# Transposes of an MX-quantised projection: TensorE against VectorE squares with transfers within SBUF

### What is the reference?

```python
# attention: windows of 256 tokens, each sees three windows; 16 heads of 64
x1 = layernorm(x + (softmax(q @ k3.T, masked) @ v3) @ Wo.T + bo)
# feed-forward: both operands rounded in blocks of 32 inputs to an FP6 grid
scales = max(max|block| / 7.5, 1e-30)
xd = nearest_on_grid(x1 / scales) * scales          # per token, 32 blocks of 32
wd = nearest_on_grid(weight / scales) * scales
out = layernorm(x1 + xd @ wd.T + bias)
```

### Which lines change?

TensorE's transposes go, with the identity matrix. VectorE transposes each 32 by 32 square where it lies. For the weight the host lays the blocks out (wft) so that this gives the wanted order at once. For a tile of activations sixteen transfers of 32 partitions by 1 KB then regroup the squares within SBUF, from tq back into xd; the halves are made from xd with a reordered view. The PSUM banks of the tile transposes now give the feed-forward product a second pair of banks. The second slot pair without projection is (7, 11), where it was (3, 7).

```diff
@@ -26,7 +26,7 @@
 NRAW = 3
 NEARLY_O, NEARLY_N, NEARLY_X = 5, 3, 2

-O_SLOTS = [s for s in range(2, NT + 2) if s not in (3, 7)]
+O_SLOTS = [s for s in range(2, NT + 2) if s not in (7, 11)]
 O_SLOT = {s: NEARLY_O + i for i, s in enumerate(O_SLOTS[:NT - NEARLY_O])}
 AHEAD_N = NEARLY_N - 2

@@ -161,8 +161,8 @@

     for k in range(16):
         put(("wfa", k), 3 * k + 3, 2.9)
-        put(("wfc", k), 3 * k + 4, 2.1)
-        chunks[3 * k + 5].append(("wt", k))
+        put(("wfc", k), 3 * k + 4, 2.7)
+        put(("wfs", k), 3 * k + 5, 0.7)
     for c in range(1, NC // 2):
         first = made["V", c, 0]
         for h, k in enumerate(lightest(max(first - 5, made["V", c - 1, 19] + 1), first - 1, 2)):
@@ -247,7 +247,8 @@

     xt = dram("xt", [NU * 128, 8 * 256])
     xq = dram("xq", [NT * T, D])
-    wk, wq, wot, wf = [dram(n, [D, D]) for n in ("wk", "wq", "wot", "wf")]
+    wk, wq, wot = [dram(n, [D, D]) for n in ("wk", "wq", "wot")]
+    wft = dram("wft", [16 * 128, 512])
     wvt = dram("wvt", [4 * 128, 8 * 256])
     bqk = dram("bqk", [128, 4 * 8])
     bo, bf = dram("bo", [1, D]), dram("bf", [1, D])
@@ -376,8 +375,9 @@
     pj = [enter(A, f"pj{i}", [128, 512], F32, True) for i in range(2)]
     leave(A)
     B = []
-    pt = [enter(B, f"pt{i}", [128, D], F32, True) for i in range(2)]
-    pff = enter(B, "pff", [128, D], F32, True)
+    pff = [enter(B, "pff1", [128, D], F32, True)]
+    pft = enter(B, "pft", [128, D], F32, True)
+    pff.insert(0, enter(B, "pff0", [128, D], F32, True))
     po = enter(B, "po", [128, D], F32, True)
     leave(B)

@@ -394,7 +394,11 @@

     def ffn_bank(t, a, b):

-        return po[:, 0:256] if t == NT - 1 and a == 768 else pff[:, a:b]
+        return pft[:, 0:256] if t == NT - 1 and a == 768 else pff[t % 2][:, a:b]
+
+    def by_inputs(a):
+
+        return a[:].rearrange("p (a k t) -> p k a t", a=4, k=8)

     def pf_of(n, j):
         return pfa[n % 2] if j == 0 else (pfb, pfc)[j - 1]
@@ -572,18 +580,8 @@
                 ins = e.matmul(bank[:, 0:256], x_lo, w_hi[:, w], start=False, stop=(kc == 7))
             ins.then_inc(s_pj, 1)

-        def transpose_wf(ev):
-            k = ev[1]
-            once(s_const, 48)
-            e.wait_ge(s_wfd, k + 1)
-            bank = bank_free(ev)
-            for i in range(4):
-                ins = e.transpose(bank[:, i * 128:(i + 1) * 128],
-                                  wfr[:, i * 128:(i + 1) * 128], ident[:])
-            ins.then_inc(s_pj, 1)
-
         def project(ev):
-            {"K": project_kq, "Q": project_kq, "V": project_v, "wt": transpose_wf}[ev[0]](ev)
+            {"K": project_kq, "Q": project_kq, "V": project_v}[ev[0]](ev)

         def scores(n):

@@ -680,17 +678,6 @@
             for half in range(2 if n in O_AT else 0):
                 oproj(O_AT[n], half)

-        def transpose_xd(t):
-            e.wait_ge(s_qd, t + 1)
-            if t == 0:
-                e.wait_ge(s_exp, 3 * NB)
-            if t >= 2:
-                e.wait_ge(s_xtl, t - 1)
-            for kc in range(8):
-                w = slice(kc * 128, (kc + 1) * 128)
-                ins = e.transpose(pt[t % 2][:, w], xd[t % 2][:, w], ident[:])
-            ins.then_inc(s_t, 1)
-
         def ffn(t, half):
             if half == 0:
                 e.wait_ge(s_xth, t + 1)
@@ -698,12 +685,11 @@
             if t == 0 and half == 0:
                 e.wait_ge(s_wfin, 32 * 4)
                 e.wait_ge(s_cfree, NB)
-            if t >= 1:
-                e.wait_ge(s_y, 2 * (t - 1) + half + 1)
+                e.wait_ge(s_exp, 3 * NB)
+            if t >= 2:
+                e.wait_ge(s_y, 2 * (t - 2) + half + 1)
             for a, b in PIECES[2 if t == NT - 1 else 1][half]:
                 bank = ffn_bank(t, a, b)
-                if a == 768:
-                    e.wait_ge(s_z, 2 * NT)
                 for kc in range(8):
                     w = slice(kc * D + a, kc * D + b)
                     hi, lo = [x[t % 2][:, kc * 128:(kc + 1) * 128] for x in (xth, xtl)]
@@ -712,13 +698,10 @@
                     ins = e.matmul(bank, lo, wf_hi[:, w], start=False, stop=(kc == 7))
                 ins.then_inc(s_f, 1)

-        transpose_xd(0)
         for s in range(2, NSLOT):
             if s in O_SLOT:
                 oproj(O_SLOT[s], 0)
                 oproj(O_SLOT[s], 1)
-            if s - 1 < NT:
-                transpose_xd(s - 1)
             if s - 2 < NT:
                 ffn(s - 2, 0)
                 ffn(s - 2, 1)
@@ -805,10 +786,14 @@
                 e.wait_ge(s_raw[n % NRAW], 16 * (n // NRAW + 1))
             ident_act(hi, src).then_inc(s_whi, 1)

+        def split_wf(k):
+            if k >= 1:
+                e.wait_ge(s_wfsp, 32 * k)
+            e.wait_ge(s_wft, k + 1)
+            ident_act(wfst[0][:], wfe[:]).then_inc(s_wfh, 1)
+
         def split_chunk(ev):
             hi, lo, bank, bias = chunk_places(ev)
-            if ev[0] == "wt" and ev[1] >= 1:
-                e.wait_ge(s_wfsp, 32 * ev[1])
             if ev == ("K", 0, 0):
                 e.wait_ge(s_small, 48)
             if ev == ("Q", 0, 0):
@@ -916,14 +901,17 @@
             for ev in WEIGHTS[n]:
                 if ev[0] in ("wk", "wq", "wv", "wos"):
                     split_weights(ev)
+                elif ev[0] == "wfs":
+                    split_wf(ev[1])
             if n in N_AT:
                 norm_1(N_AT[n])

         def xt_hi(t):
-            e.wait_ge(s_t, t + 1)
+            e.wait_ge(s_xg[t % 2], 256 * (t // 2 + 1))
             if t >= 2:
                 e.wait_ge(s_f, 2 * (t - 1))
-            ident_act(xth[t % 2][:], pt[t % 2][:]).then_inc(s_xth, 1)
+            ident_act(xth[t % 2][:].rearrange("p (k a t) -> p k a t", k=8, a=4),
+                      by_inputs(xd[t % 2])).then_inc(s_xth, 1)

         xt_hi(0)
         for s in range(2, NSLOT):
@@ -1006,6 +994,12 @@
             e.wait_ge(s_wa, 8 * k + 8)
             e.tensor_tensor(s3(wfr[:]), s3(wfr[:]), spread_to(wfs[:, 16:32], 16),
                             op=ALU.mult).then_inc(s_wfd, 1)
+            e.wait_ge(s_wfd, k + 1)
+            e.transpose(wfe[:], wfr[:]).then_inc(s_wft, 1)
+
+        def split_wf(k):
+            e.wait_ge(s_wfh, k + 1)
+            sub(wfst[1][:], wfe[:], wfst[0][:]).then_inc(s_wfl, 1)

         def mask_probs(n, j):
             g = 3 * n + j
@@ -1099,6 +1093,8 @@
             e.wait_ge(s_qa, 8 * t + 2)
             e.reciprocal(rs, sc).then_inc(s_qa, 1)
             e.wait_ge(s_qa, 8 * t + 3)
+            if t >= 2:
+                e.wait_ge(s_xg[i], 256 * (t // 2))
             e.tensor_tensor(s3(tq[i][:]), s3(z1[t % 4][:]), spread_to(rs, 32),
                             op=ALU.mult).then_inc(s_qa, 1)
             e.wait_ge(s_qa, 8 * t + 4)
@@ -1118,9 +1114,11 @@
             i = t % 2
             e.wait_ge(s_qa, 8 * t + 8)
             if t >= 2:
-                e.wait_ge(s_t, t - 1)
+                e.wait_ge(s_xtl, t - 1)
             e.tensor_tensor(s3(xd[i][:]), s3(tq[i][:]), spread_to(qs[i][:, 32:64], 32),
                             op=ALU.mult).then_inc(s_qd, 1)
+            e.wait_ge(s_qd, t + 1)
+            e.transpose(tq[i][:], xd[i][:]).then_inc(s_xt, 1)

         e.memset(ones[:], 1.0).then_inc(s_init, 1)
         e.memset(btmp[:], 0.0).then_inc(s_init, 1)
@@ -1202,7 +1202,8 @@
             e.wait_ge(s_xth, t + 1)
             if t >= 2:
                 e.wait_ge(s_f, 2 * (t - 1))
-            sub(xtl[t % 2][:], pt[t % 2][:], xth[t % 2][:]).then_inc(s_xtl, 1)
+            lo, hi = [a[t % 2][:].rearrange("p (k a t) -> p k a t", k=8, a=4) for a in (xtl, xth)]
+            sub(lo, by_inputs(xd[t % 2]), hi).then_inc(s_xtl, 1)

         def last_out(t):

@@ -1307,8 +1308,9 @@
                 [128, 256])).then_inc(s_rope[c % 2], 16)

         def load_wf(k):
-            e.dma_start(out=wfr[:], in_=wf[128 * (k // 2):128 * (k // 2) + 128,
-                        512 * (k % 2):512 * (k % 2) + 512]).then_inc(s_wfr, 16)
+            if k >= 1:
+                e.wait_ge(s_wft, k)
+            e.dma_start(out=wfr[:], in_=wft[128 * k:128 * k + 128, :]).then_inc(s_wfr, 16)

         def next_raw(ev):
             n = RAW_AT[ev]
@@ -1325,12 +1327,9 @@
                 load_rope(ev[1] + 2)

         def spill_wf(k):
-            e.wait_ge(s_lo, PJ["wt", k] + 1)
+            e.wait_ge(s_wfl, k + 1)
             for j in range(2):
-                dst = wf_scr[j].rearrange("p (a o) -> p a o", a=8)[
-                    :, 4 * (k % 2):4 * (k % 2) + 4, 128 * (k // 2):128 * (k // 2) + 128]
-                e.dma_start(out=dst, in_=wfst[j][:].rearrange(
-                    "p (a o) -> p a o", a=4)).then_inc(s_wfsp, 16)
+                e.dma_start(out=wf_scr[j][:, 512 * k:512 * k + 512], in_=wfst[j][:]).then_inc(s_wfsp, 16)
             if k + 1 < 16:
                 load_wf(k + 1)

@@ -1354,6 +1353,16 @@
             w = slice(2 * i * D, 2 * (i + 1) * D)
             for dst, src in zip(halves, scr):
```

(45 more changed lines are left out.)

### What did one profiled run look like?

How to read it: one execution, slowest core, us unless ns; L and a number is a source line. 1 busy time by engine, 2 the same in 40 slices (tenths; PEclk the granted TensorE clock), 3 DMA queues, 4 the chain that set the end, 5 groups by cost and what they waited for, 6 DMA issues and landing times.

```text
span 1220.1 us, 28402 instructions; the slowest of 8 cores (1210.2 to 1220.1 us)
## 1 busy us (share of the span) xinstructions
PE 1190.5 (98%) x10288; PEld 737.5 (60%) x10288; DVE 895.7 (73%) x1396; ACT 718.3 (59%) x1130; POOL 87.4 (7%) x100
## 2 busy tenths in 40 slices
PE   6999999999989999999999999999899999999998
PEld 5757655777746577776557676655455444444444
DVE  5678788778868967887997787656488766655563
ACT  4566676676747756666667667656462535353443
POOL 0000000000000000000000000001010110101000
PEclk9999999999999999999999999999999999999999
DMA  9713444334343622445254332278887554633121
GB/s 276 221 35 84 119 96 102 65 96 101 64 99 79 173 52 56 107 90 117 48 138 109 68 73 58 53 178 231 219 207 187 135 143 107 149 94 70 52 50 72
DMA packets 87386, 136.35 MB, mean 112 GB/s; under 512 B 23632, under 2 KB 57680, under 8 KB 87248
## 3 DMA queue, kind: packets, MB, share of 16 engines
q1 hardware_dynamic: 73424, 84.20, 23.6%
q0 software_dynamic: 13824, 50.34, 21.8%
HBM read 59.02 MB, written 25.17 MB: 69 GB/s over the span
## 4 chain that ended last, share of the span: by engine, by line
PE 88%; DMA 4%; issue 3%; DVE 2%; ACT 2%; SPq 0%; POOL 0%; ACTq 0%; DVEq 0%; POOLq 0%
PE pj L555 10%; PE pj L557 9%; PE pj L556 9%; PE pv L635 8%; PE sps L611 8%; PE pj L570 5%; PE pj L572 5%; PE pj L571 5%; PE pff L710 4%; PE pff L711 4%; PE pff L712 4%; PE po L664 4%; PE po L665 4%; PE po L666 4%; DMA pfa<-pfb 2%
## 5 line engine op out<-in xcount | busy, mean ns | idle before, releaser
L570 PE MATMUL pj<-wv_hi,xs 128*128 128x256 bf16 x592 | 161.6, 273 | 0.4 <-DVE wv_lo L948 0.4
L572 PE MATMUL pj<-wv_hi,xs 128*128 128x256 bf16 x592 | 161.4, 273 | 0.0
L571 PE MATMUL pj<-wv_lo,xs 128*128 128x256 bf16 x592 | 161.3, 273 | 0.0
L836 ACT ACTIVATE pfa<-sps,killb 128x1024 f32<-128x1024 f32 (+3 forms) x88 | 74.8, 879 | 142.2 <-PE sps L611 141.6
L1015 DVE TENSOR_TENSOR pfa<-pfa,mask 128x768 f32<-128x768 f32 x64 | 61.3, 957 | 111.3 <-ACT pfa L836 111.3
L635 PE MATMUL pv<-ph,vt 128*64 128x256 bf16 (+1 forms) x1536 | 113.2, 260 | 8.9 <-DVE cn L1041 8.9
L555 PE MATMUL pj<-xs,wk_hi 128*128 128x512 bf16 x312 | 118.5, 380 | 0.0
L556 PE MATMUL pj<-xs,wk_hi 128*128 128x512 bf16 x312 | 118.2, 379 | 0.0
L557 PE MATMUL pj<-xs,wk_lo 128*128 128x512 bf16 x312 | 118.2, 379 | 0.0
L611 PE MATMUL sps<-qt,kt 64*128 64x256 bf16 (+1 forms) x2304 | 116.4, 252 | 0.0
L1264 POOL DMA_DIRECT2D pfa<-pfb x64 | 55.6, 869 | 823.7 <-DVE pl L948 818.7
(11 more groups left out here) (153 smaller groups left out, 2438.1 us busy)
## 6 DMA issues: line engine op xcount, KB each, us to landing
pfa<-pfb POOLq DMA_DIRECT2D x64, 512.0 KB, 4.6
xst<-xt SPq DMA_DIRECT2D x20, 512.0 KB, 10.2
xr<-xq SPq DMA_DIRECT2D x16, 512.0 KB, 3.9
xr<-bob POOLq DMA_DIRECT2D x16, 512.0 KB, 5.3
z<-bfb POOLq DMA_DIRECT2D x16, 512.0 KB, 6.6
out<-ot SPq DMA_DIRECT2D x15, 512.0 KB, 2.6
raw<-wk SPq DMA_DIRECT2D x8, 512.0 KB, 4.1
raw<-wvt SPq DMA_DIRECT2D x8, 512.0 KB, 4.8
```

The source lines that it names most:

```text
L570: e.matmul(bank[:, 0:256], x_hi, w_hi[:, w], start=(kc == 0), stop=False)
L571: e.matmul(bank[:, 0:256], x_hi, w_lo[:, w], start=False, stop=False)
L572: ins = e.matmul(bank[:, 0:256], x_lo, w_hi[:, w], start=False, stop=(kc == 7))
```

### How long did it take before?

| | before |
|---|---|
| time, median of 3 | 1222.41 us (lowest 1221.17) |
| profiled execution | 1221.68 us, its span 1220.1 us |
| TensorE busy | 1190.5 us (98%) |
| VectorE busy | 895.7 us (73%) |
| ScalarE busy | 718.3 us (59%) |
| chain that ended last | TensorE 88%, DMA 4%, issue 3%, VectorE 2%, ScalarE 2% |
| VectorE busy in 60 to 900 us | 652.5 of 840 us |
| VectorE busy in 1100 to 1120 us | 11.4 of 20 us |
| TensorE not busy in 60 to 900 us | 13.5 us |
| store of an output tile, issue to landing | 2.6 us |
| granted TensorE clock | 0.995 to 0.996 on all cores |

### Faster or slower?

The edit cost 0.92% of the run time.

The kernel is slower: 1233.91 us (median; lowest 1230.74), against 1221.79 us for the kernel before, run beside it. The ratio is 1.0092, 95% interval 1.0078 to 1.0107. That is 12 us more where 16 us less were forecast. One of the four executions of each kernel was far slower (1386 and 1414 us, the first with one die's cores at a lower granted clock); it counts in the medians and is left out of the ratio. The profiled execution has a span of 1229.1 us on its slowest core.

What follows compares the result with a forecast made beforehand. The prediction took TensorE to bound the kernel: 1222.4 us less 20.9 us of transposes plus 3.7 us of waits gave 1205 us, with 1206 us likeliest after small attention delays; range 1198 to 1217 us.

Steps and rivals of the forecast that it cites:

- TensorE sets the pace, and 13.9 + 7 us of transposes leave it: TensorE, busy 98% of the span where the change acts, loses tile transposes of 13.9 us and weight transposes of some 7 us.
- A square transpose costs VectorE as much as another pass, and the weight blocks fit into its idle time: On VectorE a weight block takes 0.69 us, a tile about 1.2 us; most of 11 us added in attention fits.
- For VectorE's work of slot 15, a short one, TensorE waits about 2 us: In slot 15, without projection, VectorE needs 12.4 us against TensorE's 10.4 us, so TensorE waits about 2 us.
- Sixteen transfers at 0.53 us of issue take 8.4 us, and only the last tile pays: The last tile's transfers take 8.4 us, some 2.6 us more to land; its operand comes 1.7 us late for TensorE.
- The strongest way to no gain: issues at 1 us each, and VectorE's passes in the way of the attention rounds, 1224 us: VectorE passes delay splitting in attention rounds; sixteen 1 us issues lose about 1.2 us a tile: 1224 us; no separate chance.

### Why was the prediction wrong?

The change was slower, 1233.9 against 1221.8 us (ratio 1.0092, 1.0078 to 1.0107), where 1206 us and a range up to 1217 us were forecast. The main cause is the issuing of sixteen transfers a tile on the SyncE queue: 13 us a tile, one behind the other, in the path of the next tile. With four transfers a tile, which moved the same bytes in the same 1 KB pieces behind the same VectorE transposes but left out the crossing of partitions, the kernel took 1206.3 us (ratio 0.9876): 26 us hang on the number of transfers. A slot below is one tile's share of every engine's list: a long one has an output projection and a feed-forward product on TensorE (20.7 us), a short one only the product (10.4 us).

Step by step:

- *TensorE sets the pace, and 13.9 + 7 us of transposes leave it.* Right in kind. Its busy time fell from 1190.5 to 1173.5 us, 17.0 of the 20.9 us, with more matmuls at the lower clock. But TensorE set the pace no longer: its share of the chain of waits fell from 88% to 62%. With only the weight transposes moved to VectorE the kernel took 1215.1 us, ratio 0.9954: 5.6 us, somewhat under the 7 us said.
- *A square transpose costs VectorE as much as another pass, and the weight blocks fit into its idle time.* Right: 711 ns a block and 1246 ns a tile, where 0.69 and about 1.2 us were assumed. The Trainium skill ("Vector Engine (DVE) Microarchitecture Reference", section 3.8) says that the transposition is pipelined so that one element a cycle and lane is sustained, and that the array is 32 by 32. The trace agrees: the transposition of 1024 columns takes 1246 ns and an ordinary two-operand pass over them 1226 ns.
- *For VectorE's work of slot 15, a short one, TensorE waits about 2 us.* Near, where the queue is out of the way: with four transfers TensorE's one wait for a low half is 2.6 us. In the change itself it is 7.65 us, since VectorE comes late into that slot.
- *Sixteen transfers at 0.53 us of issue take 8.4 us, and only the last tile pays.* This is the step that failed, twice. The size: it is 0.63 us from issue to issue at the usual pace, 10.0 us a tile in the last slots, and 12.5 to 14.7 us in the others. For the last tile the 1.7 us forecast came out as a wait of 1.62 us, by luck: the issues took 10.0 us in place of 8.4 us, and TensorE had itself lost 7.65 us just before. The place: the regrouping was taken to run beside TensorE's long slots with time to spare, and each tile's time was held against TensorE's slot alone. But ScalarE's list has the root of another tile behind the high half that waits for the landing, and VectorE's scale back of the next tile waits for that root. This closes a loop of 19.5 us a tile. Against a long slot of 20.7 us it goes unseen; at a short one of 10.4 us it falls 9 us behind TensorE, and this is only won back at 1.2 us a long slot. After the second short slot TensorE waits, 1.1 and 4.3 us.
- *The strongest way to no gain: issues at 1 us each, and VectorE's passes in the way of the attention rounds, 1224 us.* This named the right transfers, with 1.2 us lost a tile as its price, but gave the case too little weight, and it left out the loop and the clock. The attention rounds were not delayed: their last matmul started 5.3 us earlier than before.

Two runs show where the 26 us lie. With ScalarE's root moved ahead of the high half, and all sixteen transfers kept, the kernel took 1221.0 us (ratio 0.9995): 12 us back, 7.5 us of the profiled stretch in the middle slots, where no wait was left, and 3.4 us at the end. With VectorE's tile transposes left out and the sixteen transfers kept it took 1223.2 us (ratio 1.001): 1.25 us less in each turn gave 10 us, and not the 26 us that four transfers gave. The remaining 14 us of the first run lie mostly at the start of the slots, where it still lost 9.5 us against the kernel with four transfers. In the change itself the queue there holds the loads of the feed-forward weight behind one regrouping (TensorE waits 2.8 us for them) and then issues two regroupings in a row, 25.4 us; VectorE's list waits until the first of them has landed, and TensorE waits 4.2 us for the operation behind. At the end VectorE's and ScalarE's own lists take 19.0 us a tile, so VectorE is still late in slot 15. Slots 3 and 7 without projection in place of 7 and 11 changed nothing (ratio 1.0093).

The queue had looked idle. In the kernel before it waited 212 us for finished output tiles, which the profile does not count against any engine, and in the kernel after 70 us. The Trainium skill ("DMA: Bandwidth & Descriptors", section "Issuing engines are not separate DMA queues") says that the sequencer's time to initiate a DMA is usually small relative to the DMA itself. For one transfer of this kernel the issue is the smaller part, 0.6 us against 1.9 us to landing; over the sixteen of a tile it was not, 13 us of issue against 1.8 us for the landing of the last.

Part of the loss is TensorE's clock. In the stretches of 20 us in which TensorE stood still for 3 to 8 us, the mean granted clock was 0.91 and 0.87, as part of them ran at the lower of the two levels, 1.2 GHz; behind such a wait matmuls of 128x512 took up to 634 ns in place of 379 ns. The median core of either die had a mean of 0.996 before, 0.988 and 0.986 after, and 0.995 again with four transfers a tile. How much of the 26 us is clock and how much is waiting was not measured apart. As an estimate from the two traces, TensorE's waits in the slots are 21.7 us with sixteen transfers and 2.6 us with four, of a difference of 24 us, which leaves some 5 us for the clock.

### What carries over to other kernels?

Many small transfers are a serial job of the queue that issues them, about 0.6 us each here whatever their size, and no engine's busy time shows it: count the issues, multiply, and hold the product against the shortest stage that must hide it, not against the mean one. When a step gets a long latency, follow the lists of the other engines behind every instruction that waits for it; an unrelated entry behind such a wait (here a root) can tie one tile to the next, and its order is worth as much as the step itself. A change of two halves should be timed in halves: here the weight half alone was a gain of 0.5%.

### What did the runs show of the hardware?

- The issue of a transfer within SBUF took a median of 591 ns for 32 partitions by 1 KB, 595 ns for 128 partitions by 1 KB and 497 ns for 128 partitions by 4 KB: in these three neither more pieces nor more bytes lengthened it.
- The same issue took up to 1.8 us in some places. Right behind an output store and two accumulating transfers of GpSimd (issued at 1061.17, 1060.69 and 1061.29 us) five of the first eight issues took 1.1 to 1.5 us. Right behind an output store alone (1139.73 and 1158.95 us) sixteen issues took 10.2 and 10.0 us, nearly all at 0.59 us. So the store by itself does not slow them; that GpSimd's transfers in flight do is a guess that was not tested by itself.
- A square transpose by VectorE of 4-byte elements took 2 to 3% longer than a plain pass of its size (711 against 692 ns, 1246 against 1226 ns).
